# Decoder layer with routed experts: TensorE's expert stage without a loop, four semaphores for the adding stores, and the tail fills on two queues

**Trace summary.** How to read it: one execution, slowest core, us unless ns; L and a number is a source line. 1 busy time by engine, 2 the same in 40 slices (tenths; PEclk the granted TensorE clock), 3 DMA queues, 4 the chain that set the end, 5 groups by cost and what they waited for, 6 DMA issues and landing times. The chain is left out here.

```text
span 1188.7 us, 26474 instructions
## 1 busy us (share of the span) xinstructions
PE 1032.7 (87%) x5474; PEld 763.2 (64%) x5475; DVE 797.4 (67%) x1924; ACT 749.1 (63%) x2546; POOL 805.4 (68%) x670
## 2 busy tenths in 40 slices
PE   4788999999989989999999876479999999999893
PEld 3566666666666666666666655357777777677672
DVE  4589999899899999998998987323333333333331
ACT  3677887888878878878888774234444444344341
POOL 1167887887888878878878877335555555555555
PEclk9889999999999999999999987679999999999996
DMA  6111212212112112112121121646665665665654
GB/s 212 33 33 65 84 37 74 71 36 84 62 36 91 55 41 87 55 58 69 55 80 48 52 88 46 193 85 99 107 102 97 102 100 98 98 104 92 97 99 49
DMA packets 82904, 94.43 MB, mean 79 GB/s; under 512 B 13011, under 2 KB 74163, under 8 KB 82870
## 3 DMA queue, kind: packets, MB, share of 16 engines
q0 software_dynamic: 27168, 37.05, 18.0%
q1 hardware_dynamic: 55270, 55.69, 16.4%
q10 hardware_dynamic: 432, 1.31, 0.3%
HBM read 45.94 MB, written 48.06 MB: 79 GB/s over the span
## 5 line engine op out<-in xcount | busy, mean ns | idle before, releaser
L465 POOL TENSOR_TENSOR av<-prob,kv 128x1024 f32<-128x1024 f32 x128 | 362.4, 2854 | 0.5 <-ACT prob L683 0.4
L1002 PE MATMUL bank<-w_gu,prod 128*128 x576 | 201.6, 473 | 17.0 <-issue 15.0
L490 POOL DMA_INDIRECT expert_rows<-row,row_u x128 | 128.7, 1006 | 104.1 <-DVE row_u L1262 68.5
L524 POOL DMA_INDIRECT out_x<-av,token x72 | 111.1, 1543 | 92.5 <-issue 29.7
L1164 DVE TENSOR_REDUCE attn<-av 128x64 f32<-128x1024 f32 x128 | 155.2, 1213 | 12.2 <-POOL av L465 9.1
L1359 DVE COPY av<-bank 88x256 f32<-88x256 f32 x144 | 60.6, 421 | 150.2 <-PE bank L1010 150.1
L1136 DVE TENSOR_REDUCE bank<-prod 128x64 f32<-128x1024 f32 x128 | 153.0, 1218 | 0.0
L1130 DVE TENSOR_TENSOR prod<-bank,kv 128x1024 f32<-128x1024 f32 x128 | 150.0, 1213 | 4.3 <-PE bank L800 4.3
L1002 PEld LDWEIGHTS bank<-w_gu,prod 128*128 128x128 f32 x576 | 109.7, 193 | 63.5 <-issue 27.2
L1017 PE MATMUL bank<-w_d,av 88*128 x576 | 149.0, 381 | 0.0
L752 ACT ACTIVATE prod<-bank 128x176 f32<-128x176 f32 x144 | 45.7, 317 | 122.8 <-PE bank L1002 122.8
(11 more groups left out here) (176 smaller groups left out, 2403.1 us busy)
## 6 DMA issues: line engine op xcount, KB each, us to landing
prod<-expert_rows SPq DMA_DIRECT2D x144, 136.5 KB, 2.4
w_gu<-in_w_gu SPq DMA_DIRECT2D x16, 352.0 KB
expert_rows<-padding SPq DMA_DIRECT2D x16, 273.0 KB
xin<-in_x SPq DMA_DIRECT2D x32, 128.0 KB, 3.1
ctx_t<-in_ctx_t SPq DMA_DIRECT2D x32, 128.0 KB, 2.3
xres<-in_x SPq DMA_DIRECT2D x32, 128.0 KB, 2.3
out_x<-x SPq DMA_DIRECT2D x32, 128.0 KB
w_d<-in_w_d SPq DMA_DIRECT2D x16, 176.0 KB
```

Source lines behind the costliest of these rows:

```text
L465: nc.gpsimd.tensor_tensor(o, pr.unsqueeze(2).to_broadcast([P, QH, XD, XH]), vv.unsqueeze(1).to_broadcast([P, QH, XD, XH]), ALU.mult).then_ ...
L490: pl.indirect_dma_start(rows_dram, bass.IndirectOffsetOnAxis(ap=row_u[T.p][:, k:k + 1], axis=0), row3[T.p][:, :], None).then_inc(scat_done ...
L524: pl.indirect_dma_start(out, bass.IndirectOffsetOnAxis(ap=token[b][:, :], axis=0), ye[b], None, compute_op=ALU.add).then_inc(add_done[b % ...
L1002: last = mm(bank[2 + p][:, 0:2 * INNER], xeT[p][:, k, :], w_gu[:, bass.ds(e, 1), k, :].rearrange("p e n -> p (e n)"), start=(k == 0), stop ...
```

**Old kernel.**

| | before |
|---|---|
| time, median of 3 runs | 1191.39 us (1190.56 to 1192.61) |
| profiled execution, its own time | 1190.75 us |
| its span | 1188.7 us |
| TensorE busy (PE) | 1032.7 us, 87% |
| GpSimd busy (POOL) | 805.4 us, 68% |
| VectorE busy (DVE) | 797.4 us, 67% |
| ScalarE busy (ACT) | 749.1 us, 63% |
| chain that ended last: DMA out_x (the adding stores), three buffers | 8% + 4% + 4% |
| chain: TensorE's up and down products, L1002 and L1017 | 6% + 4% |
| chain: register loads and issues of the tail fills, L377 and L378 | 1% + 1% |

**Computes.**

```python
x = x + retention(layernorm(x))                    # 4 heads of 64
x = x + cross_attention(layernorm(x), ctx, ctx)    # 16 heads of 16, a softmax over heads in each position
x = x + ffn(layernorm(x))

def ffn(x):                                        # E = 16 experts, K = 4, I = 176
    probs = softmax(x @ w_gate.T)
    top_w, top_i = top_k(probs, 4)
    routing_weight[t, top_i[t]] += top_w[t]
    act = silu(x @ wg[e]) * (x @ wu[e])            # 256 -> 176, for each expert
    routed = sum over e of routing_weight[:, e] * (act @ wd[e])
    shared = (silu(x @ sg) * (x @ su)) @ sd
    return routed + shared
```

**Patch.** TensorE's loop over groups of 8 expert tiles becomes straight code for all 144. The adding stores count on four semaphores in place of two, so that a store waits for the store four before it; the table of what the first tile of an expert waits for is worked out anew. Of the 16 tail fills, SyncE issues eight and ScalarE eight.

```diff
+AB = 4
+TAILS = 8
-        add_done = [sem(f"add_done{p}") for p in range(2)]
+        add_done = [sem(f"add_done{p}") for p in range(AB)]
 (SyncE, fill_tails)
-                for e in range(E):
+                for e in range(TAILS):
 (GpSimd)
-            def add_rows(j, half, b):
-                landed = pl.value_load(table[0:1, 2, bass.ds(j, 1)], min_val=16, max_val=16 * (NET // 2 + 1))
-                alone(pl, add_done[(b + 1) % 2], landed)
-                alone(pl, add_done[b % 2], 16 * (half + 1))
+            def add_rows(j, turn, b):
+                k = b % AB
+                landed = pl.value_load(table[0:1, 2, bass.ds(j, 1)], min_val=16, max_val=16 * (NET // AB + 1))
+                for other in range(AB):
+                    if other < k:
+                        alone(pl, add_done[other], landed + 16)
+                    elif other > k:
+                        alone(pl, add_done[other], landed)
+                alone(pl, add_done[k], 16 * (turn + 1))
                 alone(pl, S["meta_out"], j + 1)
                 alone(pl, S["ey_out"], j + 1)
                 pl.indirect_dma_start(out, bass.IndirectOffsetOnAxis(ap=token[b][:, :], axis=0), ye[b], None,
-                                      compute_op=ALU.add).then_inc(add_done[b % 2], 16)
+                                      compute_op=ALU.add).then_inc(add_done[k], 16)
 (ScalarE)
+            def tails():
+                act.wait_ge(S["tail_out"], 1)
+                for e in range(TAILS, E):
+                    r = act.value_load(tail_i[0:1, e:e + 1], min_val=0, max_val=ROWS - 2 * P)
+                    act.dma_start(rows_dram[bass.ds(r, 2 * P), :].rearrange("(a p) c -> p a c", a=2),
+                                  padding[:, :].unsqueeze(1).to_broadcast([P, 2, RW])).then_inc(S["fill_out"], 16)
...
                 at(T[0], gate_exp)
+                if type(n) is int and c == NT + STAGES - 3:
+                    tails()
 (TensorE)
-            def expert_group(n, last=False):
...
-            expert_group(0)
-            with pe.Fori(1, NET // GROUP - 1) as n:
-                expert_group(n)
-            expert_group(NET // GROUP - 1, last=True)
-            e_down(NET - 1, expert_of(NET - 1), 1)
+            behind, ahead = None, expert_of(1)
+            for j in range(NET):
+                if j + 1 < NET:
+                    e_up(j + 1, ahead, (j + 1) % 2)
+                further = expert_of(j + 2) if j + 2 < NET else None
+                if j + 2 < NET:
+                    e_turn(j + 2, (j + 2) // XB, (j + 2) % XB)
+                e_turn2(j, j % 2)
+                if j > 0:
+                    e_down(j - 1, behind, (j + 1) % 2)
+                behind, here, ahead = here, ahead, further
+            e_down(NET - 1, behind, (NET - 1) % 2)
 (VectorE, the table)
-            link(v.scalar_tensor_tensor(out=before_it[:, :], in0=first_it[:, :], scalar=2.0, in1=tile_no[0:1, :],
+            link(v.scalar_tensor_tensor(out=before_it[:, :], in0=first_it[:, :], scalar=float(AB), in1=tile_no[0:1, :],
                                         op0=ALU.mult, op1=ALU.add))
-            link(v.tensor_scalar(table[0:1, 2, :], before_it[:, :], 1.0, None, ALU.add))
-            link(v.tensor_scalar(table[0:1, 2, :], table[0:1, 2, :], 1, 4, ALU.arith_shift_right,
+            link(v.tensor_scalar(table[0:1, 2, :], before_it[:, :], float(AB), None, ALU.max))
+            link(v.tensor_scalar(table[0:1, 2, :], table[0:1, 2, :], 2, 4, ALU.arith_shift_right,
                                  ALU.arith_shift_left))
```

More of the change, by code:

```diff
@@ L426, in _ @@
             groups(sp, NET // XB - 1, lambda n, j, b: load_rows(j + XB, n + 1, b), XB)
-            for p in range(2):
-                sp.wait_ge(add_done[p], 16 * (NET // 2 + 1))
+            for p in range(AB):
+                sp.wait_ge(add_done[p], 16 * (NET // AB + 1))
             for p in range(2):
@@ L537, in _ @@
                 pl.wait_ge(x3_done[p], 16 * NT // 2)
-            groups(pl, NET // GROUP, lambda n, j, b: add_rows(j, GROUP // 2 * n + b // 2, b), GROUP)
+            groups(pl, NET // GROUP, lambda n, j, b: add_rows(j, GROUP // AB * n + b // AB, b), GROUP)
         @block.scalar
@@ L752, in silu, with weigh @@
                 nc.scalar.activation(he[p], bank[2 + p][:, 0:INNER], ACT.Silu).then_inc(S["eh_out"], 1)
-            def weigh(j, half, b):
+            def weigh(j, turn, b):
                 act.wait_ge(S["ey_ps"], j + 1)
                 act.wait_ge(S["meta_out"], j + 1)
-                past(act, add_done[b % 2], 16 * (half - 2))
+                past(act, add_done[b % AB], 16 * turn if type(turn) is not int or turn >= GROUP // AB else 0)
                 nc.scalar.activation(ye[b], bank[6 + b % 2][:, 0:D], ACT.Copy, scale=weight[b][:, 0:1]
@@ L768, in expert_step @@
                 if not first:
-                    weigh(j - 1, GROUP // 2 * n + (b - 1) // 2, (b - 1) % GROUP)
+                    weigh(j - 1, GROUP // AB * n + (b - 1) // AB, (b - 1) % GROUP)
             xT_out(0, 0)
@@ L776, in _ @@
                 expert_step(NET // GROUP - 1, NET - GROUP + b, b, turn=b < GROUP - 2, up=b < GROUP - 1)
-            weigh(NET - 1, NET // 2 - 1, GROUP - 1)
+            weigh(NET - 1, NET // AB - 1, GROUP - 1)
         @block.tensor
@@ L1019, in e_down @@
                 last.then_inc(S["ey_ps"], 1)
-            def expert_group(n, last=False):
[L1024 to L1038, removed]
             e_turn(0, 0, 0)
-            e_up(0, expert_of(0), 0)
+            here = expert_of(0)
+            e_up(0, here, 0)
             e_turn(1, 0, 1)
-            expert_group(0)
-            with pe.Fori(1, NET // GROUP - 1) as n:
-                expert_group(n)
-            expert_group(NET // GROUP - 1, last=True)
-            e_down(NET - 1, expert_of(NET - 1), 1)
+            behind, ahead = None, expert_of(1)
[10 more added lines that the diff above has]
+            e_down(NET - 1, behind, (NET - 1) % 2)
         @block.vector
@@ L1359, in e_turned, with row_meta @@
                 v.tensor_copy(aeT[p].rearrange("p a b -> p (a b)"), bank[4 + p][0:HI, 0:D]).then_inc(S["eaT_sb"], 1)
-            def row_meta(j, turn, half, b8):
+            def row_meta(j, turn, add_turn, b8):
                 b = b8 % XB
@@ L1365, in row_meta @@
                 dve.wait_ge(xe_in[b], 16 * (turn + 1))
-                past(dve, add_done[b % 2], 16 * (half - 2))
+                past(dve, add_done[b8 % AB], 16 * add_turn if type(add_turn) is not int or add_turn >= GROUP // AB else 0)
                 past(dve, S["ey_out"], j - GROUP + 1)
@@ L1375, in expert_step @@
                 if meta:
-                    row_meta(j + 2, GROUP // XB * n + (b + 2) // XB, GROUP // 2 * n + (b + 2) // 2, (b + 2) % GROUP)
+                    row_meta(j + 2, GROUP // XB * n + (b + 2) // XB, GROUP // AB * n + (b + 2) // AB, (b + 2) % GROUP)
             dve.wait_ge(S["tab_out"], 1)
```

**Forecast.** The prediction took TensorE and the adding stores with two in flight, at almost the same pace, to bound the kernel behind 743 us. It summed -21 - 12 + 4.5 = -28.5 us, from 1191.4 to about 1163 us, range 1152 to 1180.

**After the run.** The edit saved 2.5% of the run time.

| | before | after |
|---|---|---|
| time, median | 1192.0 us (1190.56 to 1194.36, 4 runs) | 1162.8 us (1158.26 to 1162.96, 4 runs) |
| profiled execution, its own time | 1190.75 us | 1158.26 us |
| its span | 1188.7 us | 1156.5 us |

The ratio after to before is 0.9745, with a 95% interval of 0.9727 to 0.9762: 30.4 us faster (28.4 to 32.5), each end being 1192.0 us times one minus an end of the interval; the medians differ by 29.2 us. The profiled execution of the changed kernel is the quickest of its four; the other three took 1162.7 to 1163.0 us, at a mean granted clock of 0.958 to 0.959 where the profiled one had 0.965. So the two traces differ by 32.2 us, more than typical runs do, and no trace shows where the others spent 4.5 us more.

A forecast was written before the change was run, and what follows sets the result against it.

The forecast's parts named there:

- TensorE's halts: Expert stage, tile 3 to 143: 25 us above 349 us go to short halts, slower clock and store backlog; 21 saved.
- The reserve of 4 us for fetching new code: Expert stage on TensorE: only 21 of 25 us taken as saved, since constant fetching of new code may leave some.
- The lower clock that was named: Expert stage on TensorE: reduced clock behind a few short halts, part of the 25 us; no size of its own.
- Which part brings them: Expert stage: straight code removes the loop turns, four semaphores the store backlog; together 21 of 25 us saved.
- The end: Last weighting at 1169.08, last adding store at 1183.24; with four in flight, 12 of these 14 us saved.
- The fills: Passage to the experts: ScalarE's eight issues put about 9.3 us before the last tile's row numbers; costs 4.5 us.
- The way to the other side: Expert stage: fetching straight code costs 0.3 us a tile, 43 us, giving about 1203 us; chance of slower 0.05.

**Why the prediction was right, and where its reasons were thin.**

The prediction was 1163 us with a range of 1152 to 1180, and 1162.8 us was measured. The main cause: before the change the adding stores, with two in flight, were the slowest chain of the expert stage, 391.9 us for 143 steps, and hid what TensorE's loop cost. Four in flight took that limit away, and only then was straight code worth anything. Four semaphores alone made the kernel 22 us faster (ratio 0.9816), straight code alone 3 us slower (1.0026), both together 39 us faster (0.9673), and the divided fills took back a few.

That the forecast came so close is in part luck. In the two traces the three savings and costs were -25.1, -11.7 and +4.6 us, -32.2 in sum, where -21, -12 and +4.5 were named, -28.5 in sum. The medians of the runs differ by 29.2 us because typical runs of the changed kernel took 4.5 us more than the traced one.

- **TensorE's halts: 25 us between tile 3 and tile 143, of which 21 would go.** The place was right and the size nearly: all 25.1 went, 373.9 us became 348.8. The reserve of 4 us for fetching new code was not needed in the changed kernel: from tile 3 on, no step between up products took over 2.6 us, save one of 2.88 at 831.8 us, where TensorE waits for VectorE and VectorE for a store (the first stores of the stage still go off one by one, 5 us apart). The lower clock that was named was there too: behind the two longest halts of the kernel before, at 1016.7 and 1105.4 us, a step took 4.26 us at a granted clock of 0.60 and 0.61, and in the changed kernel the granted clock is 1.00 from 830 to 1140 us.
- **Which part brings them.** The prediction said that straight code removes the turns and the semaphores the backlog, as two savings side by side, though it began by saying that TensorE and the stores had almost the same pace. This step was incomplete. The kernel with both parts lies 20 us below the sum of its parts. Spread over all tiles, the stores took 2.74 us each (391.9 / 143: 2.44, and 2.5 more at each of 16 expert starts), TensorE with its loop 2.61 (365.6 / 140, where four semaphores keep the stores out of its way), and TensorE without the loop 2.49. With the stores slowest, removing TensorE's halts alone only moved its waiting: the loop turns of about 1 us became waits for buffers of up to 3.5 us. The prediction had read TensorE's pace from the trace and not the stores' own; the times between adding stores would have shown 389 us of 392 as their own limit.
- **The end: stores eight tiles behind, 14 us, of which 12 would go.** Measured from the last up product to the end, 25.0 us became 13.3, so 11.7 went; from the last weighting to the last adding store, as the prediction measured it, 14.2 us became 3.1. The trace of before shows the stores six tiles behind, not eight: when the last weighting was ready, six stores had yet to begin (1171.49 to 1183.24 us). What stays behind TensorE is partly the last expert start, where the stores still wait for all before them.
- **The fills: ScalarE's eight issues stand in front of the last tile's normalization, and cost 4.5 us.** Mechanism and order held: the row numbers came at 772.4 (about 772 was named), the scatter at 773.4, and the last fill was issued at 763.0 as before. Alone the part cost 4.1 us (2.0 to 6.0). Against the kernel with the two other parts, the whole change is 0.72% or 8.6 us slower, each of the two ratios with an interval of about 2 us to either side and taken on other occasions; the traces give 3.6 us for that pair, counted from the instruction that releases the fills to the end. So a few microseconds are shown; whether the rest of the 8.6 is the fills or the occasion stays open.
- **The way to the other side: fetching straight code costs 0.3 us a tile.** It did not come about: in the changed kernel TensorE stepped 2.49 us. Straight code alone did end 3 us slower, by stores that took 397.2 us where a kernel with the loop took 393.8 on the same occasion; whether the fetching is behind that stays open.

On the divided fills, the Trainium skill (Trainium Kernel Development and Optimization, Key Constraints) says that transfers issued from several queues share the same 16 DMA engines, and that issuing from several engines only saves issue time. No run here tests the sharing. Of the issue time nothing was saved, since ScalarE came to its eight when SyncE had just ended its own (753.3 and 754.5 us).

**What to carry to other kernels.**

Before costing the removal of a halt, write down the pace of every chain that runs through the stage, the stores' as well as TensorE's, rare waits (here, an expert's first tile) spread over all tiles. A change to a chain that is not the slowest brings nothing or costs (here straight code alone, with TensorE at 2.61 us a tile and the stores at 2.74); a change to the slowest brings only the way down to the next (here 22 us). Where two are within some per cent, lift both in one change, and try each part alone afterwards: here one of the three parts, the divided fills, was a loss hidden by the gain of the others. Issues put on a second engine delay what stands behind them in its order (here the last normalization, by 9 us), so put them behind the last work that others wait for.

**What the runs showed of the hardware.**

A turn of TensorE's loop over eight tiles cost 1.0 us on average, 17 times, with next to no instruction fetch: in the loop kernel with four semaphores the DMA view from 800 to 1150 us has 2 packets in the instruction queue q8, of 16 KB each. The changed kernel has 19 there, one in about 18 us, and TensorE did not halt for them. The Trainium skill (Runtime: NRT & Kernel Launch, Instruction fetch mechanics) says that instructions are refilled in blocks of 16 KiB, prefetched in sequence while the engine runs, and that a taken branch to outside the window costs a fetch. The first two agree with the trace: 17 more packets over the whole run (30 against 13) carry 0.28 MB more, 16.5 KB each. The third does not account for these turns, which cost 1.0 us without a fetch in most of them.

The fetches may hold up the stores. The DMA view of the kernel with straight code alone, from 965 to 968 us: queue, packets, MB, share of 16 engines.

```profile
q0 software_dynamic: 151, 0.14, 45.2%
q1 hardware_dynamic: 135, 0.13, 15.9%
q8 instruction: 1, 0.02, 2.0%
```

2.0% of 16 engines for 3 us is one engine for 1.0 us. The adding stores of the same kernel around it:

```profile
965.83 1.54 POOL L524 DMA_INDIRECT out_x<-ret_terms,token  x1 [1.33 <-DVE weight L1358]
967.78 1.54 POOL L524 DMA_INDIRECT out_x<-ret_terms,token  x1 [0.41 <-ACT av L759]
971.67 1.54 POOL L524 DMA_INDIRECT out_x<-av,token  x1 [2.34 <-DMA out_x<-ret_terms,token]
```

The third store waits for the first to land and goes off 5.84 us behind it, where 4.9 is usual. Stores held up in this way stand at 951.0, 971.7, 1031.1, 1073.2, 1093.8, 1115.4 and 1138.2 us, and each has a fetch 2 to 7 us before it. Each went off 0.4 to 1.7 us later than 4.9 behind the store two before it, and together that is more than the 3.4 us by which the stores took longer than with the loop on the same occasion (397.2 against 393.8). But one held up at 1120.9 has no fetch near it, more than half of the 17 fetches from 800 to 1150 us have no such store behind them, and kernels with the loop have such stores without any fetch near: one at 1112.6 us in the kernel before, two at 890.9 and 912.1 us in the kernel with the divided fills alone. This rests on the match in time alone; no run took the fetches away, so it stays open why straight code alone is slower and not the same.
